# Holding back the prefetch, keeping TensorE occupied and shortening the last sum, where the first scale of a ternary feed-forward is found

## The chip, the cores and the metric

One Trainium2 chip, eight cores, the same program on each. Every core computes 1024 of the 8192 tokens and reads all of the weights from memory itself. The metric is the device time of the slowest core in microseconds, median of several runs. One further execution is recorded by the hardware profiler; its page shows the slowest core.

## The reference, cut to what matters

```
# x: 8192 tokens x 2048.  L = layernorm
x = L(x + attn(x))                      # attn: low-rank products, x @ Wb @ A @ Wc + D * x
scale(W) = mean(|W|) + 1e-8
q(W)     = clip(round(W / scale), -1, 1) * scale
up, gate = x @ q(W_up).T, x @ q(W_gate).T          # W_up, W_gate: 8192 x 2048
x = L(x + (silu(up) * gate) @ q(W_down).T)         # W_down: 2048 x 8192
```

The scale of a matrix is the mean over all of it. So nothing of W_up can be quantised before the whole of W_up (64 MB) has been read and summed.

## The kernel before, in words

Each weight matrix is cut into 64 chunks of 128 x 2048 floats (1 MB); they are numbered n = 0 to 191 (w_up 0 to 63, w_gate 64 to 127, w_down 128 to 191).

**First stage, to about 244 us.** SyncE (SP) loads the 64 chunks of w_up through eight buffers `slot[0..7]`, reusing a buffer when its chunk is summed (L213 to L229). The absolute sums are shared: ScalarE (ACT) takes the chunks of the list `sca` (an Abs with `accum_out`, L469), VectorE (DVE) those of `vec` (a `tensor_reduce`, L620), one column of `acc_u` per chunk. Chunk 6, the second-to-last to come, is split between both engines (L503, L660). The last chunk comes as four pieces of 512 columns into `slot[7]`, with a semaphore `d_l[q]` each; ACT sums pieces 0 and 2 (L507), DVE pieces 1 and 3 (L664). Between the loads the attention part and first layernorm of the eight token tiles run; their result, transposed and in bf16, is `s_fm`.

**The first scale.** TensorE (PE) multiplies all 68 columns of `acc_u` by a matrix of ones (L394, fp32), so that each partition holds the totals of the columns; DVE reduces these 68 to one number (`accr`, L678) and makes three scalars of it in `hc` (`threshold`, L669 to L673, semaphore `v_h`). Chunk 0 is then quantised to `tern` in four parts of 256, 256, 512 and 1024 columns, later chunks whole; `quant` is two DVE instructions (L685, L688).

**Second stage.** For n = 0 to 127 PE runs 32 products of 128x128 by 512 columns per chunk (L418) into `ps[n % 4]`. Chunk n waits for its quantised weights and, from n = 4 on, for the evacuation of chunk n - 4: the Silu on ACT (L545) for w_up. `quant(n)` waits for PE to be done with chunk n - 3 (`tern` has three buffers).

**The loads of the second stage.** The chunks to be quantised come again from memory. Chunks 0 to 7 still lie in `slot`; from chunk 8 on (`RES = 8`) SP loads them into three buffers `stq` (L241), the first three as soon as the attention part no longer needs the space they lie in, each later one when `quant` has freed its buffer. Beside them the sums of w_gate are taken: ACT issues the loads of w_gate itself (`load_sum`, L511) into four buffers (`sts[0..1]`, `slot[15]`, `slot[14]`) and sums them between its Silus, two per Silu for the first seven, then one, and none after n = 16, 24, 32, 40 and 48. The order is written out: `load_sum(0)`, `load_sum(1)`, a wait for the store of token tile 7 (`d_st[7]`), `load_sum(2)`, a wait for that of tile 6, `load_sum(3)`, the sums of two chunks, then the Silu of n = 0. The stores of the layernorm's results to the scratch `z_scr` are issued by GpSimd (POOL, L289) after `v_h` has reached 3, first those of tiles 7 and 6.

The scales of w_gate and w_down are made in the same way with `total(m, into)` (L389), one fp32 product with one column.

Of the kernel before, what the change touches and what calls it, by code (L numbers as in the profile page):

```python
# [7 lines left out]
F32, BF16 = mybir.dt.float32, mybir.dt.bfloat16  # L8
AF = mybir.ActivationFunctionType
AXX = mybir.AxisListType.X  # L10
# [13 lines left out]
def build_core():  # L24
    nc = bass.Bass("TRN2", target_bir_lowering=False, dynamic_dma_scratch_size=8192)
# [11 lines left out]
    out = nc.dram_tensor("out", [T, D], F32, kind="ExternalOutput").ap()  # L37
# [3 lines left out]
    EN = es.enter_context  # L41
# [9 lines left out]
    d_l = [sem(f"d_l{q}") for q in range(4)]  # L51
# [8 lines left out]
    v_st, v_red, v_h = sem("v_st"), sem("v_red"), sem("v_h")  # L60
# [3 lines left out]
    t_h, t_mm, t_bt, t_dv = sem("t_h"), sem("t_mm"), sem("t_bt"), sem("t_dv")  # L64

    a_ut, a_sq, a_sT, a_wst = sem("a_ut"), sem("a_sq"), sem("a_sT"), sem("a_wst")
# [6 lines left out]
    identb = EN(nc.sbuf_tensor("identb", [128, 128], BF16))  # L73
    ones = EN(nc.sbuf_tensor("ones", [128, 128], F32))
    hc = EN(nc.sbuf_tensor("hc", [128, 12], F32))
    acc_u = EN(nc.sbuf_tensor("acc_u", [128, 68], F32))
    acc_s = EN(nc.sbuf_tensor("acc_s", [128, 2 * EC], F32))
    accr = EN(nc.sbuf_tensor("accr", [128, 4], F32))
    bnst = EN(nc.sbuf_tensor("bnst", [128, TT * 24], F32))
# [8 lines left out]
    with ExitStack() as s:  # L88
        slot = [s.enter_context(nc.sbuf_tensor(f"slot{i}", [128, CH], F32)) for i in range(16)]
# [7 lines left out]
    with ExitStack() as s:  # L97
# [8 lines left out]
        junk = s.enter_context(nc.sbuf_tensor("junk", [128, CH], BF16))  # L106
# [23 lines left out]
    s_fm = EN(nc.sbuf_tensor("s_fm", [128, DC * T], BF16))  # L130
# [5 lines left out]
    with ExitStack() as s:  # L136
# [3 lines left out]
        ps_r = s.enter_context(nc.psum_tensor("ps_r", [128, 512], F32))  # L140
# [5 lines left out]
    ps = [EN(nc.psum_tensor(f"ps{i}", [128, T], F32)) for i in range(4)]  # L146
# [64 lines left out]
    with nc.Block() as block:  # L211

        @block.sync  # L213
        def _(e):
            def load_u(t):
                e.dma_start(out=slot[8 + t][:], in_=u_in[128 * t:128 * (t + 1), :]).then_inc(d_u[t], 16)

            for i in range(EC):
                if i == 1:
                    load_u(0)  # L220
                if i % 6 == 0 and 0 < i < 6 * TT:
                    load_u(i // 6)
                if i >= 8:
                    sum_waits(e, i - 8)
                if i < EC - 1:
                    e.dma_start(out=slot[i % 8][:], in_=wu_in[sum_chunk(i)]).then_inc(d_w[i % 8], 16)
            for q in range(4):
                e.dma_start(out=slot[7][:, 512 * q:512 * (q + 1)],
                            in_=wu_in[7][:, 512 * q:512 * (q + 1)]).then_inc(d_l[q], 16)  # L229
            def load_z(n):  # L230
                e.dma_start(out=zb[n][:].rearrange("p (t x) -> p t x", x=512),
                            in_=z_scr[:, :, 512 * n:512 * (n + 1)].rearrange("t p x -> p t x")).then_inc(d_z[n], 16)

            for n in stq_chunks:
                if n == RES:
                    e.wait_ge(t_y, 4 * TT)
                    e.wait_ge(t_sT, 2 * TT)
                    e.wait_ge(t_r, TT)
                if n >= RES + 3:
                    e.wait_ge(v_q, v_q_of(stq_chunks[stq_load(n) - 3]))  # L240
                e.dma_start(out=quant_src(n)[:], in_=chunk_src(n)).then_inc(d_q[stq_load(n) % 3], 16)  # L241

                if n == 133:
                    e.wait_ge(*mm_done(127))
                    load_z(0)
                if n == 140:
                    load_z(1)
                if n == 150:
                    e.wait_ge(a_st, 2 * EC)
                    load_z(2)  # L250
                if n == 181:
                    e.wait_ge(*mm_done(177))
                    load_z(3)
            for t in range(TT - 1):
                e.wait_ge(a_o, 3 * (t + 1) if t < TT - 2 else 3 * (TT - 2) + 2)
                e.wait_ge(v_o, t + 1 if t < TT - 2 else TT)
                e.dma_start(out=out[128 * t:128 * (t + 1), :], in_=ost[t][:]).then_inc(d_out, 16)
            for half in range(2):
                if half:
                    e.wait_ge(a_o, 3 * (TT - 2) + 4)  # L260
                else:
                    e.wait_ge(v_o, TT + 2)
                e.dma_start(out=out[128 * (TT - 1):128 * TT, 1024 * half:1024 * (half + 1)],
                            in_=ost[TT - 1][:, 1024 * half:1024 * (half + 1)]).then_inc(d_out, 16)
            e.wait_ge(d_out, 16 * (TT + 1))
# [27 lines left out]
        def _(e):  # L293
# [95 lines left out]
                e.matmul(into[:, 0:1], ones[:], accr[:, m:m + 1], start=True, stop=True).then_inc(t_h, 1)  # L389


            e.wait_ge(v_st, len(vec) + 3)
            e.wait_ge(a_wst, len(sca) + 3)
            e.matmul(ps_r[:, 0:68], ones[:], acc_u[:, 0:68], start=True, stop=True).then_inc(t_h, 1)  # L394
            e.wait_ge(a_sT, 2 * TT)

            for n in range(2 * EC):

# [56 lines left out]
        def _(e):  # L455
# [49 lines left out]
            for q in (0, 2):  # L505
                e.wait_ge(d_l[q], 16)
                e.activation(out=junk[:, 1024 + 256 * q:1536 + 256 * q], in_=slot[7][:, 512 * q:512 * (q + 1)],  # L507
                             func=AF.Abs, accum_out=acc_u[:, 64 + q:65 + q]).then_inc(a_wst, 1)

            def load_sum(j):  # L510
                e.dma_start(out=gate_buf[sum_buf(j)][:], in_=sum_src(j)).then_inc(d_s[sum_buf(j)], 16)  # L511
# [61 lines left out]
        def _(e):  # L573
# [82 lines left out]
            for i in range(6 * TT, EC - 2, 2):  # L656
# [2 lines left out]
            e.wait_ge(d_w[6], 16 * 8)  # L659
            e.tensor_reduce(out=acc_u[:, 62:63], in_=slot[6][:, 0:1024], axis=AXX,  # L660
                            op=ALU.add, apply_absolute_value=True).then_inc(v_st, 1)
            for q in (1, 3):
                e.wait_ge(d_l[q], 16)
                e.tensor_reduce(out=acc_u[:, 64 + q:65 + q], in_=slot[7][:, 512 * q:512 * (q + 1)], axis=AXX,  # L664
                                op=ALU.add, apply_absolute_value=True).then_inc(v_st, 1)

            def threshold(m, total):

                e.tensor_scalar(out=col(m, 1), in0=total[:, 0:1], scalar1=-2.0 ** -25, scalar2=-5e-9,  # L669
                                op0=ALU.mult, op1=ALU.add).then_inc(v_h, 1)  # L670
                e.tensor_scalar(out=col(m, 0), in0=total[:, 0:1], scalar1=2.0 ** -25, scalar2=5e-9,
                                op0=ALU.mult, op1=ALU.add).then_inc(v_h, 1)
                e.tensor_scalar(out=col(m, 2), in0=total[:, 0:1], scalar1=2.0 ** -24, scalar2=1e-8,  # L673
                                op0=ALU.mult, op1=ALU.add).then_inc(v_h, 1)
                e.wait_ge(v_h, 3 * m + 3)

            e.wait_ge(t_h, 1)
            e.tensor_reduce(out=accr[:, 0:1], in_=ps_r[:, 0:68], axis=AXX, op=ALU.add).then_inc(v_red, 1)  # L678
            e.wait_ge(v_red, 1)
            threshold(0, accr)  # L680

            def quant(n, lo=0, hi=CH):

# [136 lines left out]
```

## Time and profile before

| | us |
|---|---|
| runs, median of 3 | 1580.89 (1580.01 to 1580.92) |
| profiled execution, own time | 1586.83 |
| its span, slowest core (4) | 1585.3 |
| spans of all cores | 1582.6 to 1585.3 |
| PE busy | 1410.8 |
| DVE / ACT busy | 947.0 / 484.3 |
| moved by DMA | 428.12 MB, mean 270 GB/s |

Busy time of an engine is the time in which the record shows an instruction executing; a span is the time from the first to the last instruction of a core. Microseconds below are counted from the span's start of the core named. The shares over the whole span are means over stages with different limits, so the stretch around 240 us and the one behind it have to be read by themselves.

### The profile page before, as it was taken

What the parts mean: (1) busy time and instruction counts of PE and PEld (TensorE: products, weight loads), DVE (VectorE), ACT (ScalarE), POOL (GpSimd) and SP (SyncE); (2) the same over time, 40 slices, a digit from 0 to 9 for tenths busy, and PEclk for the clock granted to TensorE, in tenths of its full rate; (3) what the DMA queues carried; (4) which work ended last, traced back from release to release, by engine and by line L of the source; (5) the groups of instructions that cost most, each with busy time, mean ns of one, the idle gap of its engine ahead of it and who ended that gap; (6) DMA issues with size and microseconds to landing.
All of it is one profiled execution on the core that took longest, in us unless ns stands there. A gap on an engine that the chain in (4) does not pass through costs nothing.

```text
span 1585.3 us, 17181 instructions; the slowest of 8 cores (1582.6 to 1585.3 us)
## 1 busy us (share of the span) xinstructions
PE 1410.8 (89%) x6600; PEld 656.2 (41%) x6600; DVE 947.0 (60%) x725; ACT 484.3 (31%) x527; POOL 48.9 (3%) x47
## 2 busy tenths in 40 slices
PE   7333208999999999999999999999999999999997
PEld 3222103444444444444444444444444444444443
DVE  3755536555555455556776677667655755756675
ACT  2655433644444434423333333331011010000104
POOL 1222100000000000000000000000000000000000
PEclk9666558999999999999999999999999999999998
DMA  9999999999999999669999999995556644444645
GB/s 293 337 336 334 333 331 301 335 324 325 326 320 325 326 329 306 209 193 328 327 327 327 326 327 329 320 315 195 185 183 196 192 173 153 143 155 159 202 143 213
DMA packets 62738, 428.12 MB, mean 270 GB/s; under 512 B 6577, under 2 KB 6833, under 8 KB 11969
## 3 DMA queue, kind: packets, MB, share of 16 engines
q1 hardware_dynamic: 42464, 283.13, 54.1%
q10 hardware_dynamic: 19042, 135.51, 26.1%
q0 software_dynamic: 1152, 8.39, 1.3%
q8 instruction: 53, 0.87, 0.2%
q14 instruction: 27, 0.22, 0.0%
HBM read 410.23 MB, written 16.78 MB: 269 GB/s over the span
## 4 chain that ended last, share of the span: by engine, by line
PE 86%; DMA 10%; DVE 1%; issue 1%; ACT 1%; SPq 0%; ACTq 0%; DVEq 0%
PE ps L418 56%; PE ps L427 28%; DMA slot<-w_up 6%; DMA slot<-u 3%; PE ps_u L358 1%; DMA dv_s<-d_vec 1%; ACT slot L469 1%; PE ps_u L299 0%; PE ps_f L329 0%; PE ps_r L369 0%; DVE bnst L637 0%; DVE acc_u L620 0%; DVE slot L633 0%; PE ps_s L343 0%; PE ps_y L382 0%
## 5 line engine op out<-in xcount | busy, mean ns | idle before, releaser
L418 PE MATMUL ps<-s_fm,tern 128*128 128x512 bf16 x4096 | 886.3, 380 | 1.9 <-DVE tern L688 1.9
L418 PEld LDWEIGHTS ps<-s_fm,tern 128*128 128x128 bf16 x4096 | 401.2, 98 | 486.1 <-issue 4.6
L685 DVE TENSOR_SCALAR tern<-stq,hc 128x2048 bf16<-128x2048 f32 x178 | 229.0, 1286 | 450.5 <-PE ps L418 245.0
L688 DVE SCALAR_TENSOR_TENSOR tern<-stq,hc,tern 128x2048 bf16<-128x2048 f32 x178 | 418.6, 2352 | 18.6
L427 PE MATMUL ps<-tern,hid 128*128 128x512 bf16 x1920 | 414.7, 379 | 0.0
L519 ACT ACTIVATE sts<-sts 128x2048 f32<-128x2048 f32 x96 | 183.4, 1910 | 324.6 <-DMA sts<-w_down 262.7
L427 PEld LDWEIGHTS ps<-tern,hid 128*128 128x128 bf16 x1920 | 187.8, 98 | 226.8 <-issue 0.5
L559 ACT ACTIVATE z<-z,nmr,rstd 128x512 f32<-128x512 f32 x32 | 23.0, 800 | 390.6 <-DMA z<-z_scr 390.6
L545 ACT ACTIVATE hid<-ps,hc 128x1024 bf16<-128x1024 f32 x64 | 71.1, 1114 | 142.1 <-PE ps L418 129.2
L358 PE MATMUL ps_u<-ident_s,slot 128*128 128x128 f32 x128 | 30.6, 420 | 79.8 <-DMA slot<-u 75.0
L469 ACT ACTIVATE slot<-slot 128x2048 f32<-128x2048 f32 x37 | 70.5, 1911 | 56.8 <-DMA slot<-w_up 56.8
L726 DVE SCALAR_TENSOR_TENSOR hid<-ps,hc,hid 128x1024 bf16<-128x1024 f32 x64 | 81.8, 1279 | 0.0
L519 ACT ACTIVATE slot<-slot 128x2048 f32<-128x2048 f32 x30 | 57.2, 1908 | 47.4 <-DMA slot<-w_gate 45.5
L620 DVE TENSOR_REDUCE acc_u<-slot 128x1 f32<-128x2048 f32 x22 | 50.2, 2282 | 28.2 <-DMA slot<-w_up 28.1
L358 PEld LDWEIGHTS ps_u<-ident_s,slot 128*128 128x128 f32 x128 | 24.4, 220 | 87.0 <-issue 86.4
L394 PE MATMUL ps_r<-acc_u,ones 128*128 128x68 f32 x2 | 0.7, 436 | 54.6 <-DVE acc_u L664 54.6
L280 POOL TENSOR_TENSOR slot<-slot,dvb 128x512 f32<-128x512 f32 x32 | 39.6, 1268 | 108.6 <-PE ps_u L358 108.6
L628 DVE CAST rb<-ps_r 64x128 bf16<-64x128 f32 x8 | 2.3, 283 | 52.7 <-PE ps_r L369 52.7
L427 PE MATMUL ps<-ternx,hid 128*128 128x512 bf16 x128 | 27.8, 379 | 0.0
L694 DVE SCALAR_TENSOR_TENSOR z<-ps,hc,z 128x512 f32<-128x512 f32 x32 | 22.1, 745 | 6.9 <-PE ps L427 6.9
L487 ACT CAST ufm<-ps_u 128x512 bf16<-128x512 f32 x32 | 18.6, 585 | 24.2 <-PE ps_u L358 24.1
L633 DVE TENSOR_TENSOR slot<-slot,ps_y 128x512 f32<-128x512 f32 x32 | 20.7, 684 | 8.0 <-PE ps_y L382 6.7
(88 smaller groups left out, 325.1 us busy)
## 6 DMA issues: line engine op xcount, KB each, us to landing
sts<-w_down ACTq DMA_DIRECT2D x64, 1024.0 KB, 10.1
stq<-w_down SPq DMA_DIRECT2D x64, 1024.0 KB, 5.9
slot<-w_up SPq DMA_DIRECT2D x63, 1024.0 KB, 23.7
stq<-w_gate SPq DMA_DIRECT2D x62, 1024.0 KB, 10.2
stq<-w_up SPq DMA_DIRECT2D x56, 1024.0 KB, 15.2
sts<-w_gate ACTq DMA_DIRECT2D x34, 1024.0 KB, 20.1
slot<-w_gate ACTq DMA_DIRECT2D x30, 1024.0 KB, 24.1
slot<-u SPq DMA_DIRECT2D x8, 1024.0 KB, 28.3
```

The costliest lines, as they stand in the source:

```text
L280: e.tensor_tensor(out=slot[8 + t][:, 512 * q:512 * (q + 1)], in0=slot[8 + t][:, 512 * q:512 * (q + 1)], in1=dvb[:, 512 * q:512 * (q + 1)], ...
L358: tp = e.transpose(ps_u[k % 2][:, 128 * j:128 * (j + 1)], slot[8 + t][:, 128 * c:128 * (c + 1)], ident[:])
L418: mm = e.matmul(pp[:, 512 * h:512 * (h + 1)], tern[n % 3][:, 128 * c:128 * (c + 1)], s_fm[:, T * c + 512 * h:T * c + 512 * (h + 1)], start ...
L427: mm = e.matmul(ps[t // 2][:, 512 * (t % 2):512 * (t % 2 + 1)], hid[:, T * (4 * g + k) + 128 * t:T * (4 * g + k) + 128 * (t + 1)], tern_of ...
L469: e.activation(out=(w if i < EC - RES else junk)[:], in_=w[:], func=AF.Abs, accum_out=acc_u[:, i:i + 1]).then_inc(a_wst, 1)
L519: e.activation(out=hid[:, T * (EC - 2):T * EC] if EC - 2 <= j < EC else w[:], in_=w[:], func=AF.Abs, accum_out=acc_s[:, j:j + 1]).then_inc ...
L545: e.activation(out=hid[:, T * n:T * (n + 1)], in_=ps[n % 4][:], func=AF.Silu, scale=col(0, 2)).then_inc(a_silu, 1)
L559: e.activation(out=zb[b][:, 512 * t:512 * (t + 1)], in_=zb[b][:, 512 * t:512 * (t + 1)], func=AF.Identity, scale=rstd1[:, t:t + 1], bias=n ...
L620: e.tensor_reduce(out=acc_u[:, i:i + 1], in_=slot[i % 8][:], axis=AXX, op=ALU.add, apply_absolute_value=True).then_inc(v_st, 1)
L685: e.tensor_scalar(out=dst[:, lo:hi], in0=src[:, lo:hi], scalar1=col(m, 1), scalar2=None, op0=ALU.is_lt).then_inc(v_qa, 1)
L688: e.scalar_tensor_tensor(out=dst[:, lo:hi], in0=src[:, lo:hi], scalar=col(m, 0), in1=dst[:, lo:hi], op0=ALU.is_gt, op1=ALU.subtract).then_ ...
L726: e.scalar_tensor_tensor(out=hid[:, T * i:T * (i + 1)], in0=ps[i % 4][:], scalar=col(1, 2), in1=hid[:, T * i:T * (i + 1)], op0=ALU.mult, o ...
```

## The change

Four edits around the first scale:

1. SP waits, ahead of its first load into `stq`, for all sums of w_up.
2. PE runs 8 products that nobody uses (`keep_awake`, 128x128 by 512 columns, bf16, into `ps[3]`) when piece 0 of the last chunk has landed, and 6 more behind the last accumulation of the total.
3. The last piece (columns 1536 to 2047) is summed by both engines: DVE takes 1536 to 1791, ACT the other 256 into a new column 68 of `acc_u`. ACT does so ahead of its first `load_sum`.
4. The first 64 columns of `acc_u` are reduced on DVE as soon as they are there; PE then accumulates six fp32 products of one column each (that sum, and columns 64 to 68 one at a time) in `ps_r`, and `threshold` reads `ps_r` directly.

```diff
 @block.sync
             for n in stq_chunks:
                 if n == RES:
+                    e.wait_ge(v_st, len(vec) + 3)
+                    e.wait_ge(a_wst, len(sca) + 4)
                     e.wait_ge(t_y, 4 * TT)
                     e.wait_ge(t_sT, 2 * TT)
                     e.wait_ge(t_r, TT)
 @block.tensor
-            e.wait_ge(v_st, len(vec) + 3)
-            e.wait_ge(a_wst, len(sca) + 3)
-            e.matmul(ps_r[:, 0:68], ones[:], acc_u[:, 0:68], start=True, stop=True).then_inc(t_h, 1)
             e.wait_ge(a_sT, 2 * TT)
+
+            def keep_awake(k):
+                for i in range(k):
+                    e.matmul(ps[3][:, 0:512], identb[:], s_fm[:, 512 * i:512 * (i + 1)], start=True, stop=True)
+
+            e.wait_ge(d_l[0], 16)
+            keep_awake(8)
+            e.wait_ge(v_red, 1)
+            e.matmul(ps_r[:, 0:1], ones[:], accr[:, 0:1], start=True, stop=False)
+            for q in range(4):
+                if q % 2:
+                    e.wait_ge(v_st, len(vec) + 2 + q // 2)
+                else:
+                    e.wait_ge(a_wst, len(sca) + 2 + q // 2)
+                e.matmul(ps_r[:, 0:1], ones[:], acc_u[:, 64 + q:65 + q], start=False, stop=False)
+            e.wait_ge(a_wst, len(sca) + 4)
+            e.matmul(ps_r[:, 0:1], ones[:], acc_u[:, 68:69], start=False, stop=True).then_inc(t_h, 1)
+            keep_awake(6)
 @block.scalar
+            e.wait_ge(d_l[3], 16)
+            e.wait_ge(a_wst, len(sca) + 1)
+            e.activation(out=junk[:, 0:256], in_=slot[7][:, 1792:2048], func=AF.Abs,
+                         accum_out=acc_u[:, 68:69]).then_inc(a_wst, 1)
 @block.vector
+            e.wait_ge(v_st, len(vec) + 1)
+            e.wait_ge(a_wst, len(sca) + 1)
+            e.tensor_reduce(out=accr[:, 0:1], in_=acc_u[:, 0:64], axis=AXX, op=ALU.add).then_inc(v_red, 1)
             for q in (1, 3):
                 e.wait_ge(d_l[q], 16)
-                e.tensor_reduce(out=acc_u[:, 64 + q:65 + q], in_=slot[7][:, 512 * q:512 * (q + 1)], axis=AXX,
+                e.tensor_reduce(out=acc_u[:, 64 + q:65 + q],
+                                in_=slot[7][:, 512 * q:1024 if q == 1 else 1792], axis=AXX,
                                 op=ALU.add, apply_absolute_value=True).then_inc(v_st, 1)
             e.wait_ge(t_h, 1)
-            e.tensor_reduce(out=accr[:, 0:1], in_=ps_r[:, 0:68], axis=AXX, op=ALU.add).then_inc(v_red, 1)
-            e.wait_ge(v_red, 1)
-            threshold(0, accr)
+            threshold(0, ps_r)
```

## Rows read from the trace of the kernel before

**Rows 1.** The page, section 2: granted clock and DMA in 40 slices.
```profile
PEclk9666558999999999999999999999999999999998
DMA  9999999999999999669999999995556644444645
```

**Rows 2.** Spans and granted clock of the cores.
```profile
core 1: 1584.0 us, clock 0.946
...
core 4: 1585.3 us, clock 0.945
...
core 6: 1584.8 us, clock 0.945
```

**Rows 3.** Chain that ended last, core 4, around 240: start, us, what.
```profile
218.19 23.69 DMA slot<-w_up
241.97 0.70 DVE acc_u L664
...
242.91 0.68 PE ps_r L394 x2
...
243.68 0.24 DVE accr L678
...
244.02 0.15 DVE hc L669
...
245.50 54.65 PE ps L418 x244
```

**Rows 4.** Timeline, core 4: start, us, engine, instruction, [idle before].
```profile
219.00 8.30 SPq L241 DMA_DIRECT2D stq<-w_up  x3
...
238.35 0.61 ACT L507 ACTIVATE junk<-slot 128x512 bf16<-128x512 f32 x1
...
240.78 1.39 ACTq L511 DMA_DIRECT2D sts<-w_gate  x2
...
250.94 2.35 DVE L688 SCALAR_TENSOR_TENSOR tern<-slot,hc,tern 128x2048 bf16<-128x2048 f32 x1
...
261.41 1.29 DVE L685 TENSOR_SCALAR tern<-slot,hc 128x2048 bf16<-128x2048 f32 x1 [0.81 <-PE ps L418]
```

**Rows 5.** Timeline of PE, core 4: small fp32 products.
```profile
16.08 1.97 PE L316 MATMUL ps_r<-wcb_s,m_s 128*128 128x64 f32 x8
...
682.44 0.28 PE L389 MATMUL ps<-accr,ones 128*128 128x1 f32 x2
```

**Rows 6.** Windows of cores 4 and 5: PE, PEld, DVE, ACT, POOL; granted clock; DMA share; GB/s.
```profile
245.50:249.20 3.70, 3.70 (x9) 1.29 (x10) 3.39 (x6) 0.00 (x0) 0.69 (x2) 0.50 0.98 332
...
249.20:250.00 0.80, 0.80 (x4) 0.26 (x2) 0.70 (x2) 0.00 (x0) 0.00 (x0) 0.54 0.97 410
```

**Rows 7.** SP's DMA queue, core 4, 244.4 to 262: packets, MB, share.
```profile
q1 hardware_dynamic: 49, 0.31, 4.6%
```

**Rows 8.** Windows of core 4, columns as in rows 6.
```profile
244.40:254.00 9.60, 8.50 (x31) 3.47 (x32) 9.06 (x11) 0.00 (x0) 1.26 (x2) 0.75 1.01 384
254.00:256.00 2.00, 2.00 (x11) 0.92 (x10) 1.90 (x2) 0.00 (x0) 0.00 (x0) 1.00 0.62 258
256.00:260.00 4.00, 4.00 (x20) 1.82 (x19) 3.90 (x3) 0.00 (x0) 0.00 (x0) 1.00 0.35 84
...
290.00:450.00 160.00, 160.00 (x744) 72.51 (x742) 84.77 (x48) 78.89 (x77) 3.91 (x4) 1.00 0.99 328
```

**Rows 9.** Timeline of ACT, core 4, and the DVE row that marks PE's chunk 19.
```profile
261.13 1.91 ACT L519 ACTIVATE sts<-sts 128x2048 f32<-128x2048 f32 x1 [19.79 <-DMA z_scr<-slot]
...
379.68 2.12 ACT L545 ACTIVATE hid<-ps,hc 128x1024 bf16<-128x1024 f32 x2 [0.51 <-ACT sts L519]
...
385.73 1.29 DVE L685 TENSOR_SCALAR tern<-stq,hc 128x2048 bf16<-128x2048 f32 x1 [3.16 <-PE ps L418]
```

**Rows 10.** What PE waited for on core 1: us, times, longest.
```profile
PE ps L418 <- ACT hid L545: 2.4, 3, 1.7
```

**Rows 11.** Stores to and loads from the scratch, core 4.
```profile
DMA to landing us min/median/max: 12.1/15.0/16.0
```

More of the change, by code:

```diff
@@ L75, in build_core @@
     hc = EN(nc.sbuf_tensor("hc", [128, 12], F32))
-    acc_u = EN(nc.sbuf_tensor("acc_u", [128, 68], F32))
+    acc_u = EN(nc.sbuf_tensor("acc_u", [128, 69], F32))
     acc_s = EN(nc.sbuf_tensor("acc_s", [128, 2 * EC], F32))
```

## The prediction

> **What bounds the kernel now.** I read the page first. PE is busy for 1410.8 us of 1585.3, but not evenly: in slices 4 to 6 its clock is at half, since it has little to do, while the DMA engines are full; from slice 8 on the clock is full to the end [rows 1]. So the kernel is a load-bound stage of 244 us and then some 1330 us of TensorE. What lies between them, and whatever makes PE wait later, adds to the time in full; nothing else does. The spans of the cores come next, because the time is that of the slowest: 1585.3 us on core 4, but core 6 is only 0.5 us behind it and core 1 only 1.3 us [rows 2]. Then the chain of core 4 around the change: the last piece of w_up lands at 241.9, DVE sums it in 0.70, PE makes the total in 0.68, DVE reduces it in 0.24, the first scalar starts at 244.02 and PE's first useful product at 245.50 [rows 3]. The whole crossing from landing to work is 3.6 us, which caps what edits 2 to 4 can bring. Last I looked at the second stage on every core, since loads are moved. Its DMA is full (share 0.99, 328 GB/s) [rows 8], and on core 1 PE already waits for Silus, 2.4 us in all, which themselves queue behind sums of w_gate; cores 6 and 2 show the same row with 2.3 and 0.8 us, the other five none [rows 10]. On core 4 PE does not wait; its tightest place is the Silu of n = 16, done at 380.8 where PE needs it at 385.6 (0.1 before the DVE instruction that chunk 19's end releases): 4.8 us of room [rows 9].
>
> **The last sum, edits 3 and 4.** The last piece costs DVE 0.70 for 512 columns [rows 3]. Half of it should cost some 0.4 on DVE; on ACT, where 512 columns take 0.61 [rows 4], I estimate 0.4 and 0.15 for reading the accumulator. So the sums end at 242.5 and not 242.67, 0.15 sooner. DVE's reduction leaves the chain: 243.59 to 244.02, of which about 0.1 stays as the step from PE to DVE, so 0.33 is saved. Against that stand six fp32 products instead of one. Each is two passes, as the rows with x2 show. A pass of a small fp32 product takes 0.24 us where eight of them follow each other (1.97 / 8) and 0.14 at full clock (0.28 / 2) [rows 5]. Two products can only follow the last sums: 0.56 to 0.97 against 0.68 now, between 0.12 gained and 0.29 lost. On data alone, the threshold would come 0.2 to 0.6 sooner. The added DVE reduction of 64 columns lies in DVE's waiting ahead of the last piece and costs nothing; without that cover it would cost what L678 does, 0.24.
>
> **The unused products, edit 2.** They start when piece 0 has landed. ACT starts on that piece at 238.35 without a wait [rows 4], so it is there by about 238.1. At the low clock a product of 512 columns takes 0.41 to 0.43 us (9 in 3.70) [rows 6], at the full clock 0.215 (744 in 160 us, so 6.9 for a chunk of 32) [rows 8]. Eight take 3.4 us and end at 241.5; then come the six accumulations, twelve passes, 1.7 to 2.9 us, so the total is there between 243.2 and 244.4. PE's own queue, not the data, may thus set the threshold: at 243.3 to 244.5 against 244.02. I take 243.9, as the clock should rise somewhere within it: on core 4 it is still at half in the 3.7 us after the first useful product, on core 5 it rises only near the end of the stretch of 249.2 to 250.0, whose mean is 0.54 [rows 6]. The start of the chain gains 0.1, at best 0.7, at worst it loses 0.5.
>
> The clock is the larger part. Now the first nine products of chunk 0 run at half rate, and chunk 1 ends at 261.3, 17.2 us behind the threshold (DVE's wait at 261.41) [rows 4]. At full clock from the start DVE would set the pace: chunk 1 is quantised 9.4 us after the threshold (at 253.3 now [rows 4]) and needs 6.9 on PE, in all 16.3. That is 0.9 us gained on core 4, and more (to 1.6) where the clock rises late, as on core 5. The six products behind the total take 1.3 us at full clock and lie within the 1.5 us from threshold to first useful product; at the low clock they take 2.5 and delay chunk 0 by 1.0, which DVE's pace absorbs. Edits 2 to 4 together: about 1.0 us sooner on core 4, between 0.3 and 2.2.
>
> **The held loads, edit 1.** What it removes is competition: three loads of 1 MB are issued at 219.0 to 227.3, while w_up is still on its way [rows 4]. They stand behind w_up in SP's queue, but engines that are done with their share of w_up go on to them, and take bandwidth from those that are not. The last piece could come sooner; from ACT's start on piece 0 at 238.35 to the last landing at 241.9 pass 3.6 us for three pieces of 0.26 MB, which at 328 GB/s take 2.4 [rows 3, 4, 8]. I bound the gain by nothing and by 2 us, and take 1.0, near that difference of 1.2. The threshold follows only as far as piece 0 comes sooner too.
>
> The Trainium skill (DMA: Bandwidth & Descriptors, Latency and other measured facts) says of HBM access "0.2 µs avg, 2 µs at high load" and that a lighter load makes the fixed cost smaller; by it up to 1.8 us would come off the last landing instead of my 1.0. The trace of before has no lightly loaded landing here to compare.
>
> What it costs is the head start. Of the 3.15 MB held, all but 0.31 MB had been moved by 244.4 [rows 7], so 2.8 MB, and 0.1 MB of w_gate, whose loads ACT now issues 1.8 us later than 240.78 [rows 4]. After the change nothing moves from the last landing to about 244.4 (0.6 for the sums, and an estimate of 2 from issue to first bytes: between 256 and 260, when ACT's next loads come due, the traffic is 84 GB/s [rows 8]). Part is made good: from 254 to 260 the DMA engines had little to do, 258 and 84 GB/s where 384 were reached just before [rows 8], room for 0.25 + 1.20 = 1.45 MB. If w_up lands 1.0 sooner, 0.3 more. So 1.1 MB stay missing (0.3 at best, 2.0 if the gap moves along instead of filling), and at 328 GB/s that is 3.4 us (0.9 to 6).
>
> Who is late by it? Queued behind SP's new wait are only the loads of stq, needed first at 289, so quantisation is covered by 30 us. ACT is the one: it stands until both stores to z_scr have landed (261.13, after 19.79 us idle) [rows 9], and those stores now share the engines with five loads that used to be nearly through. All its sums, and the Silus queued between them, come 3.4 us later, and behind 290 us the DMA queues are full, so nothing is made up until the first iteration without a sum, n = 16. Core 4 has 4.8 us of room less the 1.0 that PE is earlier, and just absorbs it. Cores 1 and 6 have none: PE waits longer for Silus, and since that wait hangs on the sums, the earlier start there is lost as well. They end at 1584.0 + 3.4 = 1587.4 and 1584.8 + 3.4 = 1588.2, against 1585.3 for the slowest now: 2.1 to 2.9 us longer.
>
> The Trainium skill (DMA: Bandwidth & Descriptors, Queues, rings and completion order) says that each DMA engine goes round between the queues that have work. By that the two stores, alone with one other queue now, would get a third of the engines and land later; the trace agrees so far that the stores take 15.0 us in the median, six of eight of them in the full stage [rows 11].
>
> **Sum.** On the profiled execution +2.5 us. It took 1586.83, 5.9 more than the runs' median, and where those 5.9 lie the profile cannot say. If some of it is slower DMA, the runs have more room ahead of their Silus; I take off a third and forecast +1.7 on the runs: 1580.9 + 1.7 = 1582.6.
>
> **Rivals.** First, the held loads are absorbed on all cores, in the runs at least: then only edits 2 to 4 count, and earlier landing: -1.0 - 0.5 = -1.5, 1579.4, to -3 if the last landing moves by 2. For it: core 4 absorbs by my own numbers. Against it: the waits of cores 1 and 6. Second, on the far side, the loss lands on one queue: SP's demand of one chunk per 6.9 us is served first, so ACT's stream, about half of the traffic, must carry the 1.1 MB alone, 1.1 / 0.165 = 6.7 us, before PE's delay throttles SP in turn. PE then loses about 5 on cores 1 and 6: +4 to +5, 1585.5. It decides from about 1.3 MB missing at 250 to 290 us. For it: SP asks for its chunks up to three ahead, 20 us, while ACT's Silus stand in line behind each sum. Third, the change does nothing that shows: the accumulations eat the start, the head start is made good: within 0.5 us, 1581.
>
> **How the numbers follow.** Moderate loss on the stalled cores (forecast) 0.42; absorbed, small gain 0.26; far loss 0.18; nothing 0.12; gain beyond 3.2 us (late landing is worth 2 and nothing stalls) 0.02. 0.2% of 1580.9 is 3.2 us, about what measurement can tell from no change. Slower by more: the far loss and a little of the forecast, 0.21. Faster by more: 0.05. Within: 0.74. The range reaches from the absorbed case, 1578.3, to the far loss, 1586.0.
>
> **What would show it.** Right: traffic near nothing between the last landing and two microseconds past the sums; ACT's first sum of w_gate 2 to 5 us behind 261; more PE waits for Silus on cores 1 and 6 between 320 and 380; clock 1.0 at the first useful product and chunk 1 done 16.3 us behind the threshold; PE working without a gap from piece 0 to the total. Wrong: PE waits on those cores unchanged, w_up's last piece more than 1.5 us sooner, or a Silu wait on all cores of over 5 us.

## The result: 7 us slower, and where they lie

The median of the six runs is 1588.05 us, against 1580.91 for six runs of the kernel before taken beside them: a ratio of 1.0046 with a 95% interval of 1.0032 to 1.0060. That is slower by 5.1 to 9.5 us. One of the six runs on each side (1823 and 1666 us) fell in the slow state, in which one die's cores run at a lower clock, and the ratio leaves these two out. The forecast was 1582.6 with a range up to 1586.0.

The profiled execution took 1591.23 us. First the spans of its cores (columns as in [rows 2]):

```profile
core 0: 1589.5 us, clock 0.946
core 1: 1589.6 us, clock 0.944
...
core 4: 1586.4 us, clock 0.946
core 5: 1577.6 us, clock 0.946
core 6: 1585.5 us, clock 0.946
```

The cores now lie 12 us apart (1577.6 to 1589.6), where they lay 2.7 apart before. So something happens after the first stage that costs one core much and another little. The page's granted clock (section 2, as in [rows 1]) and the row of its unused products (section 5) come next:

```profile
PEclk9666559999999999999999999999999999999999
```
```profile
L398 PE MATMUL ps<-s_fm,identb 128*128 128x512 bf16 x14 | 6.3, 627 | 46.6 <-DMA slot<-w_up 46.6
```

The unused products run once as written, behind 46.6 us of idle, and take 6.3 us of PE. Now the chain of core 4 around the threshold (the counterpart of [rows 3]):

```profile
211.35 19.59 DMA slot<-w_up
...
231.08 3.57 PE ps L398 x8
234.65 0.22 PE ps_r L403 x2
234.87 1.71 PE ps_r L409 x8
236.57 0.44 PE ps_r L411 x2
...
237.11 0.16 DVE hc L694
...
238.04 0.72 POOL z_scr L291
238.75 20.87 DMA z_scr<-slot
...
260.13 1.91 ACT sts L540
```

Two things are to be seen here. The chain no longer goes through the last sum but through PE: the eight unused products, then the accumulations. And it does not pass from DVE to the first useful product as before; it goes through a store of POOL that takes 20.87 us to land, and from there into ACT. ACT is on the path.

One caution on absolute times. In this execution the first stage was 6 us shorter: chunk 6 is summed from 230.0 on the mean of the cores, before from 235.9. Nothing speaks for the change as its cause: the kernels below with the same edit start that sum at 234.0 to 235.9. Between executions it moves by some microseconds, so all times below are taken relative to the threshold or to the sum of chunk 6.

Timeline of core 4, DVE, ACT and ACT's queue around the last piece, then PE (columns as in [rows 4]):

```profile
233.01 0.42 DVE L688 TENSOR_REDUCE acc_u<-slot 128x1 f32<-128x256 f32 x1 [0.43 <-DMA slot<-w_up]
233.06 0.42 ACT L528 ACTIVATE junk<-slot 128x256 bf16<-128x256 f32 x1
233.21 0.34 ACTq L532 DMA_DIRECT2D sts<-w_gate  x1
...
236.86 2.72 PE L398 MATMUL ps<-s_fm,identb 128*128 128x512 bf16 x6
239.38 0.93 PE L435 MATMUL ps<-s_fm,tern 128*128 128x512 bf16 x3
...
267.87 41.60 PE L435 MATMUL ps<-s_fm,tern 128*128 128x512 bf16 x192 [0.45 <-ACT hid L566]
310.61 7.07 PE L435 MATMUL ps<-s_fm,tern 128*128 128x512 bf16 x32 [1.14 <-ACT hid L566]
323.57 16.75 PE L435 MATMUL ps<-s_fm,tern 128*128 128x512 bf16 x66 [5.89 <-ACT hid L566]
```

PE's first useful product (L435) starts at 239.38, 2.3 us behind the threshold. Later PE waits three times for a Silu: 0.45, 1.14 and then 5.89 us in one piece, before chunk 11, which needs the Silu of n = 7. It waited for no Silu on this core before. The views of what PE waited for say the same of cores 1, 4, 5 and 6 (us, times, longest; the counterpart of [rows 10]):

```profile
PE ps L435 <- ACT hid L566: 8.3, 3, 6.5
...
PE ps L435 <- ACT hid L566: 7.5, 3, 5.9
...
PE ps L435 <- ACT hid L566: 1.9, 2, 1.2
...
PE ps L435 <- ACT hid L566: 5.3, 1, 5.3
```

On the mean of the eight cores that wait is 5.8 us, against 0.7 before; only core 5 (1.9) and core 3 (2.6) are spared, and they have the two shortest spans.

Now ACT on core 4, the counterpart of [rows 9]: its first sum of w_gate, and the five sums ahead of the long wait, with the Silu of n = 7 at the end.

```profile
260.13 1.91 ACT L540 ACTIVATE sts<-sts 128x2048 f32<-128x2048 f32 x1 [26.57 <-DMA z_scr<-slot]
...
295.83 1.91 ACT L540 ACTIVATE slot<-slot 128x2048 f32<-128x2048 f32 x1 [2.19 <-DMA slot<-w_gate]
...
301.35 1.91 ACT L540 ACTIVATE sts<-sts 128x2048 f32<-128x2048 f32 x1 [1.89 <-DMA sts<-w_gate]
306.73 1.91 ACT L540 ACTIVATE sts<-sts 128x2048 f32<-128x2048 f32 x1 [3.37 <-DMA sts<-w_gate]
...
312.39 1.91 ACT L540 ACTIVATE slot<-slot 128x2048 f32<-128x2048 f32 x1 [2.03 <-DMA slot<-w_gate]
319.68 1.91 ACT L540 ACTIVATE slot<-slot 128x2048 f32<-128x2048 f32 x1 [5.29 <-DMA slot<-w_gate]
322.20 1.11 ACT L566 ACTIVATE hid<-ps,hc 128x1024 bf16<-128x1024 f32 x1 [0.51 <-ACT slot L540]
```

The first sum starts 23.0 us behind the threshold (260.13 - 237.11), against 17.1 before (261.13 - 244.02, [rows 3, 9]): 5.9 later. Between it and 322 ACT waits 14.8 us for its loads (2.19 + 1.89 + 3.37 + 2.03 + 5.29). These are the corresponding waits of the kernel before, up to the same Silu, which starts there at 316.62:

```profile
303.22 1.91 ACT L519 ACTIVATE sts<-sts 128x2048 f32<-128x2048 f32 x1 [2.27 <-DMA sts<-w_gate]
...
308.81 1.91 ACT L519 ACTIVATE slot<-slot 128x2048 f32<-128x2048 f32 x1 [1.96 <-DMA slot<-w_gate]
314.10 1.91 ACT L519 ACTIVATE slot<-slot 128x2048 f32<-128x2048 f32 x1 [3.29 <-DMA slot<-w_gate]
316.62 1.11 ACT L545 ACTIVATE hid<-ps,hc 128x1024 bf16<-128x1024 f32 x1 [0.51 <-PE ps L418]
```

There it is 7.5 us (2.27 + 1.96 + 3.29). So the Silu of n = 7 starts 85.1 us behind the threshold and no longer 72.6: 12.5 later, of which 5.9 come from the late first sum and 6.6 from what lies between, in the main the longer waits for loads (14.8 against 7.5, which is 7.3; each such wait takes in a gap of some 0.5 that ACT has between two sums anyway). Until the first of these waits ACT works back to back; a Silu and two sums take 6.04 us (272.53 to 278.57) where PE takes 6.9 for a chunk, so it regains less than 1 us per chunk. On the mean of the eight cores the same Silu starts 83.3 us behind the threshold, before 75.1: 8.1 later, 4.7 of it from the first sum.

Windows of core 4 (columns as in [rows 6]), around the landing and around the long wait:

```profile
231.00:236.00 5.00, 4.92 (x16) 2.93 (x17) 1.82 (x4) 2.40 (x8) 0.00 (x0) 0.50 0.14 50
236.00:238.00 2.00, 2.00 (x8) 1.27 (x9) 0.67 (x5) 0.00 (x0) 0.00 (x0) 0.50 1.03 389
238.00:248.00 10.00, 10.00 (x43) 4.25 (x42) 9.48 (x11) 0.00 (x0) 1.25 (x2) 0.92 1.00 268
239.00:240.00 1.00, 1.00 (x5) 0.42 (x4) 0.90 (x3) 0.00 (x0) 0.29 (x1) 0.69 0.90 221
...
317.70:323.50 5.80, 0.00 (x0) 0.00 (x0) 3.64 (x2) 3.12 (x3) 0.00 (x0) 0.83 0.97 335
323.50:327.00 3.50, 3.43 (x9) 1.23 (x10) 0.00 (x0) 0.00 (x0) 0.00 (x0) 0.50 0.98 318
327.00:329.00 2.00, 2.00 (x8) 0.78 (x7) 0.00 (x0) 1.29 (x1) 0.00 (x0) 0.66 1.01 352
329.00:332.00 3.00, 3.00 (x16) 1.34 (x15) 0.00 (x0) 1.83 (x3) 0.00 (x0) 1.00 0.99 298
```

Around the landing hardly anything is moved (50 GB/s) until 236; then the two w_gate loads, the three held loads and soon the two stores go together, and the engines are full at only 268 GB/s from 238 to 248, where it was 384 before [rows 8]. Core 4 is the lowest here: from 1 to 11 us behind the threshold the eight cores move 270 to 364 GB/s, 319 on the mean, against 366 to 381 and 373 before.

The clock at the start: it is still at half when the first useful product starts at 239.38, and rises within the next microsecond (0.69 from 239 to 240). So it is on cores 0, 1, 4, 5 and 6, where it rises 2.4 to 3.3 us behind the threshold; on cores 2, 3 and 7 it is full from the threshold on. Before the change it rose 4.0 us and more behind it on every core.

Behind the long wait the granted clock is 0.50, which is 1.2 GHz, for PE's next 3.5 us, 0.66 in the 2 us behind them and 1.00 again from 329: nine products in 3.43 us where 16 go into 3.00 later. From 300 to 400 us the mean clock is 0.976 over the eight cores; before it was 1.00. Not all of that is lost, since the clock falls within the wait already (0.83 from 317.7 to 323.5). Counted only while PE works, 2.4 us are lost on core 4 and 1.7 on the mean.

Over all cores, from the threshold to the second total (`total(1)`, behind chunk 63) it takes 445.8 us instead of 439.7: +6.1. The terms: 5.2 more waiting for Silus, 1.7 of clock, and against them 1.0 by which chunk 2 ends sooner behind the threshold (read by the quantisation of chunk 5, which waits for it: 23.6 us behind the threshold, 24.5 before). That makes 5.9 of the 6.1.

### The profile page after: what moved, and what is told of

Read it like the earlier page. It is cut to its first block, busy times and chain, and to the rows that moved or that the text cites. A ratio compares the mean times of both kernels' runs of the same rounds, so it can differ in the third digit from the quotient of the medians.

```text
span 1589.6 us, 17241 instructions; the slowest of 8 cores (1577.6 to 1589.6 us)
## 1 busy us (share of the span) xinstructions
PE 1420.4 (89%) x6624; PEld 661.2 (42%) x6624; DVE 946.6 (60%) x725; ACT 483.4 (30%) x529; POOL 49.4 (3%) x47
## 4 chain that ended last, share of the span: by engine, by line
PE 80%; DMA 14%; ACT 2%; DVE 2%; issue 1%; ACTq 0%; SPq 0%; POOL 0%; DVEq 0%; POOLq 0%
PE ps L435 51%; PE ps L444 28%; DMA slot<-w_up 6%; DMA slot<-u 5%; DMA slot<-w_gate 2%; DMA z_scr<-slot 1%; ACT slot L540 1%; PE ps_u L360 1%; ACT sts L540 1%; DVE acc_u L641 0%; ACT slot L486 0%; DVE bnst L658 0%; PE ps_r L371 0%; DVE slot L654 0%; PE ps L398 0%
## 5 line engine op out<-in xcount | busy, mean ns | idle before, releaser
L435 PE MATMUL ps<-s_fm,tern 128*128 128x512 bf16 x4096 | 887.1, 380 | 8.3 <-ACT hid L566 8.3
L435 PEld LDWEIGHTS ps<-s_fm,tern 128*128 128x128 bf16 x4096 | 401.0, 98 | 493.9 <-issue 13.6
L398 PE MATMUL ps<-s_fm,identb 128*128 128x512 bf16 x14 | 6.3, 627 | 46.6 <-DMA slot<-w_up 46.6
```

The costliest lines, as they stand in the source:

```text
L435: mm = e.matmul(pp[:, 512 * h:512 * (h + 1)], tern[n % 3][:, 128 * c:128 * (c + 1)], s_fm[:, T * c + 512 * h:T * c + 512 * (h + 1)], start ...
```

## The experiments

They ran on three other chips, where the kernel before takes 1587.0 to 1587.8 us; each ratio is to runs of the kernel before beside it. For each, three numbers are given beside the ratio, all means over eight cores of the profiled execution: threshold to first sum of w_gate (17.7 before, 22.4 after the change), PE's wait for Silus (0.7 and 5.8), and threshold to the second total (439.7 and 445.8).

**Which edit: the hold alone, and all but the hold.** The kernel before with only SP's two waits added:

```
                 if n == RES:
+                    e.wait_ge(v_st, len(vec) + 3)
+                    e.wait_ge(a_wst, len(sca) + 3)
```

> The kernel before plus edit 1 alone (SP holds its loads into stq until w_up is summed). Theory H (the held loads make both the early landing of w_up and the later waits): the last landing comes 7 to 9 us sooner than 241.9, ACT's first sum of w_gate stays near 260 us, PE waits for Silus 4 to 8 us on most cores, with the clock at half for some microseconds behind the longest wait, and the time is that of the changed kernel, 1587 +- 2 (ratio 1.003 to 1.006). Rival K (the unused products or the split last sum cause the loss): no more than 1582.

Measured: 1.0053 [1.0040, 1.0066]. 22.9, 8.4 and 449.6 us. The changed kernel without those two lines:

```
                 if n == RES:
-                    e.wait_ge(v_st, len(vec) + 3)
-                    e.wait_ge(a_wst, len(sca) + 4)
```

> The changed kernel without edit 1 (edits 2 to 4 alone). Theory H: last landing again near 242, chunk 1 done about 1 us sooner behind the last landing, PE waits for Silus as before (0 to 2.5 us), time 1579.5 to 1581 (ratio 0.999 to 1.000). Rival K: 1585 or more.

Measured: 0.9994 [0.9985, 1.0003]. 18.2, 1.8 and 440.3 us. What PE waited for on core 1 of the first and of the second:

```profile
PE ps L420 <- ACT hid L547: 10.9, 2, 8.7
```
```profile
PE ps L433 <- ACT hid L564: 4.8, 2, 2.7
```

The hold alone is the loss, and all of it (+8.4 us, 6.4 to 10.5). Edits 2 to 4 by themselves are worth -1.0 us (-2.4 to +0.5), which can't be told from nothing.

**Is it the Silu behind two sums?** The Silus of n = 0 to 6 are each followed by two sums, so that of n = 7 stands behind two. With one sum after n = 6 and none after n = 8 (and one each after n = 16 and 48 in their place) that Silu stands 2.5 us further forward (one sum, 263.64 - 261.13 on core 4 before), and only the later sums are shifted:

```
-                for _ in range(2 if n < 7 else 0 if n in (16, 24, 32, 40, 48) else 1):
+                for _ in range(2 if n < 6 else 0 if n in (8, 24, 32, 40) else 1):
```

In the changed kernel:

> The changed kernel with the sums of w_gate placed otherwise between the Silus: one and not two behind Silu 6, and the iterations without a sum are n = 8, 24, 32, 40 instead of 16, 24, 32, 40, 48; same loads, same sums in all. If the waits of chunk 11 for Silu 7 come from the two sums queued ahead of it, the wait of 5 to 6 us there goes and with it the half clock behind it: 1579 to 1582. If the bytes are missing whatever the order, the wait comes at a later chunk and the time stays at 1585 or more.

Measured: 0.9996 [0.9987, 1.0006]. 22.5, 1.7 and 440.2 us; the longest wait 1.2 on the mean, the clock full. Core 4, 300 to 400 us, columns as in [rows 6]:

```profile
300.00:400.00 100.00, 97.83 (x448) 44.39 (x456) 52.27 (x30) 47.11 (x46) 2.93 (x3) 1.00 1.00 327
```

The first sum is just as late, and the loss is gone, with the clock's fall. So the lateness costs only where it reaches PE, at that one Silu. The same order in the kernel before, as a control:

> The kernel before with only the order of the w_gate sums changed (one sum behind Silu 6; iterations without a sum n = 8, 24, 32, 40). Theory Q (the waits for Silus come from the sums queued ahead of them): the small waits of the kernel before (0.7 us in the mean of the cores) go too, ratio 0.998 to 1.000. If that order also brings something of its own behind 400 us (later sums late), 1.001 or more.

Measured: 0.9993 [0.9984, 1.0003], with no wait of PE for Silus left; the order alone can't be told from nothing, so e4 does not owe its 0.5% against the changed kernel to a gain that the order would bring anyway.

**How much must be held.** In the next kernel SP's first held load goes as early as before and only the other two wait (the two waits moved to `n == RES + 1`).

> The changed kernel with only the second and third load into stq held; the first goes out as before. Theory D (the loss grows with the bytes that are missing behind the threshold, 1 to 1.5 MB with three loads held): 0.6 to 1.0 MB missing, waits of PE for Silus 2 to 5 us in the mean of the cores instead of 6 to 8, ratio 1.001 to 1.004. Rival S (SP's wait itself or the sharing with the stores does it, whatever the number of loads): as with all three held, 1.0046.

Measured: 1.0037 [1.0023, 1.0051]. 19.8, 3.6 and 442.8 us. The longest wait is 3.2 us on the mean. It lies between, though by the runs not clearly below the full hold: the intervals overlap.

**Is it the missing bytes?** That was my own term: 1.1 MB less moved before 290 us. The changed kernel with the loads of the w_gate sums 6 and 7 cut to 64 of 2048 columns (the sums then cover old contents of the buffers, so w_gate's scale is not the reference's):

```
+                w = 64 if j in (6, 7) else CH
-                e.dma_start(out=gate_buf[sum_buf(j)][:], in_=sum_src(j)).then_inc(...)
+                e.dma_start(out=gate_buf[sum_buf(j)][:, 0:w], in_=sum_src(j)[:, 0:w]).then_inc(...)
```

> The changed kernel where the loads of w_gate's sums 6 and 7 bring 64 columns instead of 2048, so that 2 MB of traffic less are asked for around 270 us (the scale of w_gate is then wrong; the same instructions run). Theory D (1 to 1.5 MB missing ahead of 290 us are the loss): the long wait of PE for Silu 7 is gone, waits under 2 us in the mean of the cores, no half clock behind 300 us, ratio 0.998 to 1.000. If the loss came from the Silus' place in ACT's queue or the late stores alone, the waits stay at 5 us or more and the ratio at 1.003 or more.

Measured: 1.0040 [1.0026, 1.0053]. 22.7, 6.7 and 447.0 us. Two megabytes given back early bring nothing. ACT on core 3, from 300 us:

```profile
300.29 1.91 ACT L541 ACTIVATE slot<-slot 128x2048 f32<-128x2048 f32 x1 [0.88 <-DMA slot<-w_gate]
...
306.37 1.91 ACT L541 ACTIVATE sts<-sts 128x2048 f32<-128x2048 f32 x1 [2.45 <-DMA sts<-w_gate]
312.74 1.91 ACT L541 ACTIVATE sts<-sts 128x2048 f32<-128x2048 f32 x1 [4.36 <-DMA sts<-w_gate]
```

The waits ahead of the Silu of n = 7 are still there. On this core ACT waits for no load between its first sum (265.88) and 300, and from 275 to 289 the DMA engines are busy for only 0.60 of the time: bytes given back there find no use. What ACT could use is an earlier start, or freer DMA engines once SP loads again, some 48 us behind the threshold. The next four kernels test these two.

**An earlier start by order.** First, SP's held loads also wait for the two stores (`d_st[7]`, `d_st[6]`), so that the stores have fewer rivals:

> The changed kernel, where SP also waits for both stores to z_scr (tiles 7 and 6) ahead of its first load into stq. Theory Z (ACT is late because the stores share the DMA engines with the held loads): the stores land 12 to 15 us after their issue and not 17 to 21, ACT's first sum comes near 251 and not 260, the Silu waits of PE shrink to 2 us or less, time 1577 to 1582. Rival B (the stage behind is short of bytes in all, whoever comes first): ACT starts sooner but PE still waits, for Silus or for quantised chunks, about as long; 1584 to 1588.

Measured: 1.0065 [1.0053, 1.0078]. The first sum comes at 12.7 us behind the threshold, 9.7 sooner, and PE still waits 8.2: ACT then stands before its own loads, which go together with the held ones (on core 4 it waits 2.23, 3.24 and 5.54 us for those of its sums 3, 4 and 5). Second, the two first sums of w_gate moved ahead of the waits for the stores:

```
+            chunk_sum(0)
+            chunk_sum(1)
             (waits for d_st[7], load_sum(2), d_st[6], load_sum(3))
-            chunk_sum(0)
-            chunk_sum(1)
```

> The changed kernel where ACT takes the first two sums of w_gate, and asks for the two loads behind them, ahead of its waits for the stores to z_scr. Theory Z2 (ACT's standing still until 260 is what makes it late): first sum near 250, waits of PE for Silus under 3 us, ratio 1.000 to 1.002. Rival D (bytes are missing, not time on ACT; the engines are full from 236 on): waits of 5 us and more remain, ratio 1.003 to 1.006.

Measured: 1.0072 [1.0058, 1.0086]. The first sum comes 2.5 us behind the threshold, and yet PE waits 8.3 us. On core 4 ACT still stands until the second store has landed (268.1, 27 us behind the threshold where it was 22.5), and then 4.13 and 1.04 us more for the loads of sums 2 and 3, which could only go out behind the stores; the Silu of n = 1 stands behind those sums. Both miss what I expected. An early first sum by itself is worth nothing; in these two kernels ACT pays for it by waiting for its next loads.

**Each cause taken away by its bytes.** The stores of tiles 7 and 6 cut to 64 columns (the rest of those tiles of the scratch is filled later from w_down, so that part of the output is not the reference's):

```
+                w = 64 if t in (6, 7) else D
-                e.dma_start(out=z_scr[t], in_=slot[8 + t][:]).then_inc(d_st[t], 16)
+                e.dma_start(out=z_scr[t][:, 0:w], in_=slot[8 + t][:, 0:w]).then_inc(d_st[t], 16)
```

> The changed kernel where the stores of tiles 7 and 6 to z_scr bring 64 of 2048 columns, so that they land soon and ACT's wait for them ends early (the other columns of z_scr are filled with w_down at about 530 us; the output is then wrong in those tiles; SP waits for that filling ahead of its first load of z). Theory A (the loss is ACT's late start, through the stores): first sum of w_gate at 245 to 252, waits of PE for Silus below 2 us in the mean of the cores, no half clock behind 300, ratio 0.997 to 1.000. Rival: ACT starts early but waits for its own loads 2 and 3, which share the engines with the held ones, as where the held loads came last; then waits of 5 us and more and 1.003 or more.

Measured: 1.0009 [1.0000, 1.0019]. 10.7, 0.0 and 440.1 us. And, with the stores as they are, SP's loads of chunks 11 to 13, the first behind the three held ones (from 287.6 on core 4), cut to 64 columns (those chunks are then quantised from old contents):

```
+                w = 64 if n in (11, 12, 13) else CH
-                e.dma_start(out=quant_src(n)[:], in_=chunk_src(n)).then_inc(d_q[stq_load(n) % 3], 16)
+                e.dma_start(out=quant_src(n)[:, 0:w], in_=chunk_src(n)[:, 0:w]).then_inc(d_q[stq_load(n) % 3], 16)
```

> The changed kernel where SP's loads of chunks 11 to 13, which it issues at about 287 to 302 us, bring 64 columns instead of 2048 (the output is then wrong). Theory C (late sums have to load against SP's restart): sums 12 to 15 come without DMA waits, Silu 7 gets 6 us sooner, PE's waits fall from 6 to 8 us to under 2, ratio 0.999 to 1.001. If the restart does not matter, waits of 5 us and more and 1.003 or more. It takes away 3 MB, so part of any gain behind 320 us is the traffic itself; Silu 7 is what it is read by.

Measured: 0.9981 [0.9972, 0.9991]. 22.7, 0.4 and 438.3 us. ACT's first sum on core 4 of the first, and in the second the first sum, the sum ahead of the Silu of n = 7 and that Silu:

```profile
248.55 1.91 ACT L545 ACTIVATE sts<-sts 128x2048 f32<-128x2048 f32 x1 [11.70 <-DMA z_scr<-slot]
```
```profile
261.15 1.91 ACT L541 ACTIVATE sts<-sts 128x2048 f32<-128x2048 f32 x1 [23.81 <-DMA z_scr<-slot]
...
308.13 1.91 ACT L541 ACTIVATE slot<-slot 128x2048 f32<-128x2048 f32 x1 [0.51 <-DMA slot<-w_gate]
310.65 1.11 ACT L567 ACTIVATE hid<-ps,hc 128x1024 bf16<-128x1024 f32 x1 [0.51 <-ACT slot L541]
```

Both take PE's waits for Silus away, by different ways. With small stores the first sum comes early, while ACT's waits for its loads ahead of the Silu of n = 7 stay as long in all (13.7 us on the mean of the cores, 13.5 after the change, 9.5 before), though a part of them now falls ahead of SP's new loads. With small loads of SP the first sum is as late as ever, but those waits are 2.8 us. So two things lie on the way to that Silu: the stores that share the engines with five loads, and the loads of ACT's sums that share them with SP's new ones, among which the change has moved the load of sum 12 (issued at 287.7 on core 4, behind SP's at 285.8; before, 289.0 and 292.9). Whether one of them alone would have fitted into the room is not shown, since each edit takes away more than the change had added: small stores bring the first sum 11.6 us sooner, where the change had made it 4.7 later, and small loads of SP save 10.7 us of waits, where it had added 4.0. With SP's small loads 3 MB of traffic are gone besides, so its ratio alone says little.

Why the kernel with small stores shows no gain in its runs can be seen in its trace. The rest of tiles 7 and 6 is filled from w_down behind the last store, and then SP's chunk loads come late. Core 7, POOL and what PE waited for:

```profile
520.63 1.05 POOL L296 DMA_DIRECT2D z_scr<-w_down  x2
...
PE ps L440 <- DVE tern L716: 2.8, 2, 2.6
```

On the mean PE waits 1.6 us for a quantised chunk at about 563 to 566 us, on no core in the changed kernel. That is a cost of the experiment and not of the small stores.

**The unused products, and a version that beats both.** The changed kernel with the new order of e4 and without `keep_awake`:

> Edits 1, 3 and 4 with the changed order of the sums, but without the unused products. From the traces: with them PE reaches the accumulations 2 us after the data, last landing to threshold 3.5 us against 2.1 in the kernel before. Without them it should be 1.8 to 2.2 us, so chunk 0 is quantised 1.5 us sooner, and the half clock costs 0.9 to 1.6 of it back: ratio 0.9988 to 0.9998, within 1 us of the same kernel with them (0.9996). If the unused products are worth their 1.5 us, 1.0002 or more.

Measured: 1.0006 [0.9997, 1.0016]. 23.6, 3.0 and 442.4 us. The changed kernel without the hold, with the new order:

> The changed kernel without edit 1 and with that order of the sums. Theory Q and an idle-free start: the best of all, 1 to 3 us below the kernel before, ratio 0.998 to 0.9993. If the order only pays where loads are held, it equals the kernel without edit 1, 0.9994.

Measured: 0.9986 [0.9977, 0.9995]. 18.1, 0.0 and 438.3 us. And that one without the unused products: the kernel before, the shorter last sum with its accumulations, and the new order:

> Edits 3 and 4 with the changed order of the sums: neither held loads nor unused products. Beside the same kernel with them (0.9986): last landing to threshold 2.0 instead of 2.4 us, chunk 1 done 17.5 us behind the threshold instead of 17.3. If the unused products are worth nothing without the hold, 0.9984 to 0.9990; if the clock they raise is worth 1 us, 0.9992 or more.

Measured: 0.9977 [0.9967, 0.9987]. 19.8, 0.0 and 438.6 us. That is 3.7 us below the kernel before (2.1 to 5.2). It has the lowest ratio of all kernels run, though its interval overlaps that of the one before, and the only edits of the change in it are 3 and 4. With and without the unused products the intervals overlap both times (0.9996 and 1.0006 with the hold, 0.9986 and 0.9977 without), and with opposite signs: no run shows them to be worth anything.

From the sum of chunk 6 to the threshold, which leaves the length of the first stage out, the kernels compare so (us, means of eight cores): before 6.5, hold alone 4.7, the change 6.7, the change without the hold 6.9, e12 6.2, e10 (hold, no unused products) 4.6.

## Why the prediction was wrong

- **Last sums, edits 3 and 4: right.** 0.42 us on either engine for 256 columns, forecast 0.4. DVE's reduction is off the chain. The six products take 2.4 us with twelve passes on core 4 (0.22 + 1.71 + 0.44), forecast 1.7 to 2.9.
- **PE's queue sets the threshold: right, its price too small.** The eight unused products take 3.57 us (forecast 3.4) and the accumulations end 4.0 behind the start of the last sum on core 4; from that sum to the threshold it is 3.7 us on the mean, against 2.1 before and in e1, and 1.9 in e10, neither of which has unused products. Where nothing is held (e2), the threshold comes 6.9 us behind the sum of chunk 6 and not 6.5: 0.4 lost, forecast 0.1 gained (at worst 0.5 lost). Edits 3 and 4 alone gain 0.3 (e12, 6.2), as forecast (0.2 to 0.6).
- **Clock at the first useful product: right on three of eight cores.** In the changed kernel it is full there on cores 2, 3 and 7, in e2 on all but cores 4 and 6; on the others it rises later, though sooner than before. Chunk 4's quantisation, which waits for chunk 1 and for DVE, starts 16.6 us behind the threshold on core 4 (forecast 16.3) and 16.8 on the mean in e2, 17.6 before. Edits 2 to 4 alone: -1.0 us in the runs, forecast -1.0, but with an interval from -2.4 to +0.5 that is no confirmation.
- **Last landing sooner by the hold: right in sign, forecast a little small.** From the sum of chunk 6 to the last sum 3.0 us (2.7 to 3.0 in the kernels with all three loads held), 4.4 before: 1.4 to 1.8 sooner, forecast 1.0. In the changed kernel nothing of it reaches the threshold (6.7 us against 6.5), since PE's unused products stand in the way; without them it does (4.7 and 4.6).
- **Missing bytes: right.** From 7 us ahead of the threshold to 23 behind it 8.4 MB are moved, 9.4 before: 0.9 missing, and 1.1 to 1.3 in the others with all three loads held and nothing else moved (1.6 in e3, which holds them longer); forecast 1.1.
- **How late that makes ACT's sums: the step that failed.** The prediction turned 1.1 MB into 3.4 us at the full stage's 328 GB/s, said "core 4 has 4.8 us of room" and "just absorbs it", and let only cores 1 and 6 lose. Three things were wrong in it. The first sum hangs on the landing of two stores and not on bytes in total: with five loads beside them the second one lands after 20.9 us on core 4, where it took 15.0 before (the median of [rows 11]), and the first sum comes 5.9 us later (4.7 on the mean). Then the lateness grows: sums 11 to 15 wait for loads that go beside SP's new ones, another 6.6 us on core 4. Together 12.5 us at the Silu of n = 7 (8.1 on the mean), against 3.4. And the bytes themselves weren't the currency: giving 2 MB back (e11) changed nothing. The room at that Silu, 5.7 us on core 4 before and 3.4 on the mean (0.1 to 8.1), is used up on every core; PE then waits 4.9 us for it on the mean (0.7 to 6.5). The prediction had taken the Silu of n = 16, with 4.8 us, as the tightest place.
- **The clock, not foreseen.** A wait of 5.9 us in one piece costs core 4 a further 2.4 (1.7 on the mean of the cores), since PE comes out of it at 1.2 GHz. The prediction counted PE's waits one for one.
- **The rivals.** The far loss named the right kind of mechanism, ACT's stream carrying all of it, "PE loses about 5", but on cores 1 and 6 and by the sum +4 to +5; measured +7.1, on six of eight cores. Its price lacked the clock. The absorbed case does hold in e4, where a Silu is moved out of the way.
- **The list of signs.** Traffic near nothing at the landing (50 GB/s) was seen, and the first sum 4.7 us later on the mean (forecast 2 to 5; 5.9 on core 4); full clock at the first product only on three cores. The sign it gave for being wrong, "a Silu wait on all cores of over 5 us", is what came, on six of eight cores (of cores 0, 1, 2, 4, 6, 7: 5.3 to 6.5 in one piece).

The Trainium skill (DMA: Bandwidth & Descriptors, Queues, rings and completion order) says that a DMA engine goes round between the queues that have work. The trace agrees: the stores, with two reading queues beside them, took 20.9 us and not 15.0. The prediction had cited it and then priced the stores by nothing but the sum of bytes.

## What to carry to other kernels

Prefetches that run ahead of a critical load cost it little (here 1.4 to 1.8 us of its landing); held back, they start at the same moment as everything else that waited. Price a held transfer by who shares the engines with it then and which engine stands still for that landing, not by the megabytes over the mean rate. And look for room on the narrowest consumer behind it: here one Silu behind two sums set the price of the edit, and an order with one sum less in front of it took the price away at no cost.

## What the runs showed of the hardware

- With loads from both SP's and ACT's queue and the stores going together, full DMA engines moved 268 GB/s (core 4, 238 to 248) and 270 to 364 over the cores (mean 319, from 1 to 11 us behind the threshold); before, with the loads of SP nearly through, 366 to 381 in the same place, 384 in [rows 8].
- After a wait of 5.9 us the clock is at half for the next 3.5 us of work, 0.66 in the 2 us behind them and full from then on (core 4). The shorter waits cost little: core 5, whose longest is 1.2 us, has a mean of 1.00 from 300 to 400, core 3 with one of 2.6 us 0.98. The Trainium skill (TensorE: Matmul & The Clock Gate, HAM oscillation — how this bites in real kernels) describes waits for data that let the clock fall between bursts of products. The trace agrees, with the 0.50 behind the wait.
- A product with one fp32 column costs 0.43 us at the low clock where four follow each other (1.71 / 4), against 0.28 at the full clock [rows 5]: little less than the 0.45 of a whole bf16 product of 512 columns beside it (3.57 / 8).
